# Keys of an attention stage reloaded from DRAM in four signalled groups of heads, with 8 KB rows

## The chip, the cores and the metric

The kernel runs on 8 cores of one Trainium2 chip. Each core computes the same chain of layers for one of two batch elements (cores 0 to 3 the first, 4 to 7 the second) and writes a quarter of the last layer's output columns. The metric is the time in device microseconds of the slowest core. Before the change it is 164.08 us, the median of 3 runs (162.9 to 164.49).

## The reference, cut to what matters

Six residual layers on `x` of 2 x 128 x 128, with a context of 2 x 2048 x 128. The change touches the fourth, an attention of 128 queries over 2048 context rows with 16 heads of 8 columns, float32:

```
q = split_heads(layernorm(x) @ wq_k + wq_b)            # 16 heads x 128 x 8
k = split_heads(ctx_1024 @ wk_k + wk_b)                # 16 heads x 2048 x 8
v = split_heads(ctx_1024 @ wv_k + wv_b)
logits = q @ k.T / sqrt(8) + (1 - mask) * -1e9         # per head, 128 x 2048
attn = softmax(logits) * group_prob
x = x + (attn @ v, heads joined) @ wo_k + wo_b
```

Ahead of it come an attention over the same context, a decayed memory and a mixture of eight small experts; behind it a causal self-attention and a soft mixture of 16 experts, whose weights (wg, wu, wd) are loaded during the fourth layer.

## The kernel before, in words

Everything is written out by hand, one instruction stream per engine, and semaphores order them. The keys are projected early (L909 to L911), for all heads at once: 128 partitions are 16 heads x 8 columns, 2048 context rows lie along the free dimension in two halves of 1024. A float32 key is kept as three bfloat16 parts that sum to it (`k_parts`, written at L382, L386 and L609).

For the scores a head's 8 columns must lie on partitions that the query's parts face. One score matmul contracts over 56 rows (`ROWS`): 8 rows with the third part, and 48 rows (`PARTS` x `REPEATED`) that hold the 16 rows of parts 0 and 1 three times each, one copy for each part of the query. Row 8 + 3i + r holds copy r of row i. The first half of the context lies on partitions 0 to 55 of the tile `keys`, the second on 64 to 119 (`TILE` = 64). SP makes this arrangement by way of DRAM. It issues six stores of `k_parts` to `k_dram` (L267, 256 KB each), waits for all (`k_saved`, L268), and loads from there (L269 to L276): for the heads 0 to 3 and then for the heads 4 to 15, for each half, three loads of 16 rows (one for each copy r, written to every third partition) and one of 8 rows. `by_head` (L217) is the order in DRAM: half, head, part, column, context row. One packet is a row of 1024 bfloat16, 2 KB. The two lots of heads have a semaphore each, `keys_in0` and `keys_in1`.

All loads and stores of the kernel are issued by SP, one after the other in one hardware queue. Ahead of the keys stand the inputs (L249 to L260); behind them the weights of the last layer, `wu`, `wd`, `bd` (L280 to L282) and `wg` (L287). Last come the biases (L291), two loads that write 16 KB rows to 64 partitions each.

PE runs `scores(i)` (L1012): four matmuls (L1027) into banks 0 to 3. `scores(0)` waits for `keys_in0`, `scores(4)` for `keys_in1`; each also waits until VectorE has masked the scores of the head before (`scores_masked`). VectorE adds the mask and takes the minimum (`mask_scores`, L720), ScalarE takes the exponential (L432), PE turns the 128 x 2048 weights in four quarters (`transpose_quarter`, L1046), VectorE (L730) and GpSimd (L346, by way of a copy of ScalarE, L441) multiply them by the group factors, and PE multiplies by the values (`weigh_values`, L1065). In the head loop (L1087) PE issues for head i: three quarters of the transposes of i, `scores(i + 2)`, the last quarter of i, and the values of an earlier pair. Heads 0 and 1 have their scores ahead of the loop, behind the spreading of the queries over the partitions (L1008, copied by ScalarE at L427). The last layer's logits are at L1138.

Of the kernel before, what the change touches and what calls it, by code (L numbers as in the profile page):

```python
# [24 lines left out]
HALF = T // 2  # L25
HEADS, DH = 16, 8
PARTS = 3
# [4 lines left out]
REPEATED = 2 * DH  # L32
ROWS = DH + PARTS * REPEATED
# [7 lines left out]
CAUSAL = 1e30  # L41
FAR = 3e38
PAIRS_OF_HEADS = HEADS // 2
FIRST_HEADS = 4

QUERY_GROUPS = ((0,), (1, 2, 3), (4, 5, 6, 7), (8, 9, 10, 11), (12, 13, 14, 15))
QUERY_BANKS = (3, 4, 5, 6, 7)
# [37 lines left out]
var_ready rstd_ready xn_ready xnt_psum xnt_ready  # L85
fold_src fold_psum fold_ready qp_psum qp_ready row_psum
mask1_ready s0_psum s0_masked s0_args s0_exp pt0_psum pt0_ready pt0_late o0_psum o0_ready y0_psum
kp_psum kp_first kp_left kp_second k_parts k_saved keys_in0 keys_in1 vp_psum v_copied v_ready
decay_exp decay_one decay_log rw_psum rw_ready v0_psum v0_ready st_psum sm_ready ro_psum
h0_psum rl_psum logits_max router_exp gelu0_ready hw_ready ht_psum ht_first ht_ready f0_psum  # L90
q1_psum q_parts qr_psum queries_ready
# [28 lines left out]
def build(nc, a, out, k_dram):  # L120
    with ExitStack() as ctx:
# [3 lines left out]
        s = {name: ctx.enter_context(nc.semaphore(name)) for name in SIGNALS}  # L125
# [19 lines left out]
        k_parts = saved[:, :].bitcast(BF16).rearrange("p (r t) -> p r t", r=PARTS)  # L145
# [3 lines left out]
        keys = keys_space[:, :].bitcast(BF16).rearrange("p (h t) -> p h t", h=HEADS)  # L149
# [63 lines left out]

        ps = ctx.enter_context(nc.psum_tensor("ps", [128, 8, 512], F32))


        by_head = k_dram.rearrange("a p d h t -> (a p d h t)").rearrange("(a h p d t) -> a h p d t", a=2, h=HEADS, p=PARTS, d=DH)  # L217

        def wide(slot):

            return ps[:, 2 * slot:2 * slot + 2, :].rearrange("p a n -> p (a n)")
# [25 lines left out]
        @block.sync  # L247
        def _(sp):
            sp.dma_start(start[:, :], a["start"]).then_inc(s["start_in"], 16)  # L249
            sp.dma_start(first[:, :], a["first"]).then_inc(s["first_in"], 16)  # L250
            for half in range(2):
                at = slice(half * HALF, (half + 1) * HALF)
                sp.dma_start(ctx_t[:, at], a["ctx_t"][:, at]).then_inc(s[f"ctxt_in{half}"], 16)
                sp.dma_start(mask0[:, at].bitcast(I32), a["mask0"][:, at]).then_inc(s[f"mask0_in{half}"], 16)
            sp.dma_start(ctx_r, a["ctx_r"]).then_inc(s["ctxr_in"], 16)
            sp.dma_start(se[:, :, :], a["slots"]).then_inc(s["slots_in"], 16)
            sp.dma_start(second[:, :], a["second"]).then_inc(s["second_in"], 16)
            sp.dma_start(third[:, :], a["third"]).then_inc(s["third_in"], 16)
            sp.dma_start(mask1[:, :].bitcast(I32), a["mask1"]).then_inc(s["mask1_in"], 16)
            sp.dma_start(g_t[:, :, :], a["g_t"]).then_inc(s["g_in"], 16)  # L260


            for half in range(2):
                sp.wait_ge(s["k_parts"], 2 * half + 2)
                at = slice(half * HALF, (half + 1) * HALF)
                for p in range(PARTS):
                    sp.dma_start(by_head[half, :, p], k_parts[:, p, at]).then_inc(s["k_saved"], 16)  # L267
            sp.wait_ge(s["k_saved"], 16 * 2 * PARTS)  # L268
            for n, heads in enumerate((slice(0, FIRST_HEADS), slice(FIRST_HEADS, HEADS))):  # L269
                for tile in range(2):  # L270
                    row = TILE * tile
                    for r in range(PARTS):
                        sp.dma_start(keys[row + DH + r:row + ROWS:PARTS, heads, :],  # L273
                                     by_head[tile, heads, 0:2].rearrange("h p d t -> (p d) h t")).then_inc(s[f"keys_in{n}"], 16)
                    sp.dma_start(keys[row:row + DH, heads, :],  # L275
                                 by_head[tile, heads, 2].rearrange("h d t -> d h t")).then_inc(s[f"keys_in{n}"], 16)  # L276

            sp.wait_ge(s["s0_masked"], 4)
            sp.wait_ge(s["k_parts"], 4)
            sp.dma_start(wu, a["wu"]).then_inc(s["wu_in"], 16)  # L280
            sp.dma_start(wd, a["wd"]).then_inc(s["wd_in"], 16)
            sp.dma_start(bd, a["bd"]).then_inc(s["bd_in"], 16)  # L282

            sp.wait_ge(s["kp_psum"], 4)
            sp.wait_ge(s["vp_psum"], 4)
            sp.wait_ge(s["o0_psum"], 1)
            sp.dma_start(wg, a["wg"]).then_inc(s["wg_in"], 16)  # L287

            sp.wait_ge(s["scores_psum"], HEADS)
            for j in range(2):  # L290
                sp.dma_start(bias[j * SLOTS:(j + 1) * SLOTS], a["bgu"][j].unsqueeze(0).to_broadcast([SLOTS, PAIRS, 2, F1]))\  # L291
                  .then_inc(s["bias_in"], 16)
            sp.wait_ge(s["out_ready"], 1)
            sp.dma_start(out, y_out[:, :]).then_inc(s["out_saved"], 16)
            sp.wait_ge(s["out_saved"], 16)
# [576 lines left out]
        def _(pe):  # L872
# [109 lines left out]
            for k in range(2):  # L982
                pe.wait_ge(s["hw_ready"], k + 1)
                for n in range(2):
                    at = (2 * k + n) * 128
# [26 lines left out]
            def scores(i):  # L1012

                if i == 0:
                    pe.wait_ge(s["keys_in0"], 16 * 2 * (PARTS + 1))
                    pe.wait_ge(s["v_copied"], 4)
                if i == FIRST_HEADS:
                    pe.wait_ge(s["keys_in1"], 16 * 2 * (PARTS + 1))
                for n, heads in enumerate(QUERY_GROUPS):
                    if i == heads[0]:  # L1020
                        pe.wait_ge(s["queries_ready"], n + 1)
                if i:
                    pe.wait_ge(s["scores_masked"], i)
                for half in range(2):
                    for tile in range(2):
                        rows = slice(TILE * tile, TILE * tile + ROWS)
                        ins = mm(ps[:, 2 * tile + half, :], queries[rows, i, :], keys[rows, i, half * 512:(half + 1) * 512],  # L1027
                                 start=True, stop=True)
                ins.then_inc(s["scores_psum"], 1)
# [49 lines left out]
            spread_queries(0)  # L1079
            spread_queries(1)  # L1080
            scores(0)
            for n in range(2, 5):
                spread_queries(n)
            scores(1)
            pe.wait_ge(s["queries_ready"], 4)
            keep_busy("first exponentials", 6)
            for i in range(HEADS):  # L1087
                for n in range(3):
                    transpose_quarter(i, n)
                if i % 2 == 0 and i >= 4:  # L1090
                    gather_heads(i // 2 - 2)
                if i + 2 < HEADS:
                    scores(i + 2)
                transpose_quarter(i, 3)
                if i >= 2:
                    weigh_values(i // 2 - 1, i % 2)
# [221 lines left out]
```

## Time and profile before

| | us |
|---|---|
| median of 3 runs (lowest, highest) | 164.08 (162.9, 164.49) |
| the profiled execution | 163.63 |
| its span on the slowest core, core 7 | 161.4 |
| spans of the eight cores | 156.6 to 161.4 |
| PE busy | 138.4 (86%) |
| VectorE busy | 110.9 (69%) |
| ScalarE busy | 89.3 (55%) |
| GpSimd busy | 54.8 (34%) |

The span runs from the first to the last instruction of a core; the time holds some microseconds around it. Busy shares are averages over stages that have different limits, so a busy PE does not say that the PE is the limit everywhere. The granted clock of the PE has two levels here, 2.4 GHz (1.00) and 1.2 GHz (0.50); a stretch that has seen both stands between.

### The profile page before, as it was taken

The page shows a single profiled execution, that of the slowest core. Times are in us where ns is not written, and L with a number is a line of the kernel's source. Part 1 is how long each engine was busy: PE and PEld are TensorE (multiplying, and loading weights), DVE is VectorE, ACT ScalarE, POOL GpSimd, SP SyncE. Part 2 cuts the span into 40 slices and gives each one's busy share as a digit, 9 for nine tenths or more (in the row PEclk, how much of TensorE's full clock was granted, in tenths as well). Part 3 has the DMA queues.
Part 4 walks back from the last instruction along what each step waited for, and adds up shares of the span by engine and source line. Part 5 has one row for each costly group of instructions (what it writes and reads, how often), then busy time and mean ns, then how long its engine had stood idle before and what let it go on. Part 6 is the DMA issues. An engine that isn't in the chain of part 4 may idle for free.

```text
span 161.4 us, 2872 instructions; the slowest of 8 cores (156.6 to 161.4 us)
## 1 busy us (share of the span) xinstructions
PE 138.4 (86%) x1088; PEld 94.2 (58%) x1088; DVE 110.9 (69%) x248; ACT 89.3 (55%) x147; POOL 54.8 (34%) x63
## 2 busy tenths in 40 slices
PE   7689797559689985199999999999998868999994
PEld 7543397448557853046666656666766757455553
DVE  1345568765665889057999999999664445798862
ACT  3440687817414769245887989898910312564340
POOL 5500000210119465333467676766694110000000
PEclk9969889995975599858999999999999997799997
DMA  7899998665899999799200000000796000000000
GB/s 134 170 374 294 324 339 311 220 196 132 181 147 160 137 173 131 224 408 335 93 0 4 0 0 0 6 2 0 154 236 138 0 0 0 0 0 4 0 2 4
DMA packets 5501, 20.31 MB, mean 126 GB/s; under 512 B 752, under 2 KB 1008, under 8 KB 4720
## 3 DMA queue, kind: packets, MB, share of 16 engines
q1 hardware_dynamic: 5488, 20.13, 50.1%
q8 instruction: 8, 0.13, 0.3%
q14 instruction: 5, 0.04, 0.1%
HBM read 18.54 MB, written 1.59 MB: 125 GB/s over the span
## 4 chain that ended last, share of the span: by engine, by line
PE 50%; DMA 22%; SPq 8%; DVE 7%; issue 6%; ACT 3%; POOL 1%; POOLq 0%; DVEq 0%
PE ps L1046 18%; DMA keys_space<-k_dram 13%; PE ps L1065 10%; DMA early<-in_mask 7%; SPq L273 5%; PE ps L1027 4%; PE ps L1161 4%; DMA k_dram<-saved 2%; PE ps L1143 2%; PE ps L1170 2%; PE ps L1138 2%; PE ps L1181 2%; SPq L275 1%; DVE lg L584 1%; PE ps L1212 1%
## 5 line engine op out<-in xcount | busy, mean ns | idle before, releaser
L346 POOL TENSOR_TENSOR weighted<-pc,g_t 128x512 f32<-128x512 f32 x30 | 37.8, 1280 | 27.6 <-ACT pc L441 27.6
L720 DVE CUSTOM_DVE_ANT_0 lg<-ps,mask 128x2048 f32<-128x2048 f32 x16 | 36.7, 2291 | 10.2 <-PE ps L1027 9.8
L1046 PE MATMUL ps<-start,lg 128*128 128x128 f32 x256 | 37.3, 294 | 0.9 <-ACT lg L432 0.9
L1046 PEld LDWEIGHTS ps<-start,lg 128*128 128x128 f32 x256 | 29.8, 149 | 13.6 <-issue 8.9
L432 ACT ACTIVATE lg<-lg,cols 128x2048 f32<-128x2048 f32 x16 | 32.1, 2007 | 8.5 <-DVE cols L720 8.5
L730 DVE TENSOR_TENSOR weighted<-ps,g_t 128x512 f32<-128x512 f32 x34 | 21.9, 684 | 3.5 <-PE ps L1046 3.5
L441 ACT ACTIVATE pc<-ps 128x512 f32<-128x512 f32 x30 | 16.3, 583 | 6.0 <-PE ps L1046 5.9
L310 POOL TENSOR_TENSOR rstd<-ve,minus_half 128x1 f32<-128x1 f32 x6 | 3.7, 613 | 43.5 <-DVE ve L535 43.5
L1065 PE MATMUL ps<-weighted,v 128*32 128x256 f32 x256 | 17.6, 400 | 0.0
L1027 PE MATMUL ps<-keys_space,queries 56*128 56x512 bf16 x64 | 11.1, 431 | 5.1 <-DMA keys_space<-k_dram 4.6
L883 PE MATMUL ps<-ones 128*128 128x128 f32 x80 | 14.0, 326 | 1.0 <-POOL ones L312 1.0
L883 PEld LDWEIGHTS ps<-ones 128*128 128x128 f32 x80 | 12.7, 239 | 1.8 <-POOL ones L312 1.0
L1065 PEld LDWEIGHTS ps<-weighted,v 128*32 128x32 f32 x256 | 7.1, 112 | 5.9 <-issue 2.6
L373 ACT ACTIVATE lg<-lg,cols 128x512 f32<-128x512 f32 x4 | 3.2, 803 | 7.6 <-DVE cols L594 7.6
L427 ACT ACTIVATE queries<-ps 128x512 bf16<-128x512 f32 (+2 forms) x5 | 2.6, 510 | 7.8 <-PE ps L1008 7.8
L1027 PEld LDWEIGHTS ps<-keys_space,queries 56*128 56x128 bf16 x64 | 1.9, 97 | 8.1 <-DMA keys_space<-k_dram 4.8
L502 ACT ACTIVATE weighted<-ps 128x256 f32<-128x256 f32 x8 | 3.1, 382 | 5.6 <-PE ps L1170 5.6
L878 PE MATMUL ps<-start,xn 128*128 128x128 f32 x6 | 2.0, 328 | 4.6 <-DVE xn L539 4.6
L906 PE MATMUL ps<-context,t 128*128 128x512 f32 x8 | 5.3, 822 | 0.5 <-DMA context<-in_ctx_t 0.5
L1008 PE MATMUL ps<-q_split,spread 32*128 32x128 bf16 x48 | 4.8, 303 | 0.5 <-DVE q_split L695 0.3
L1161 PE MATMUL ps<-context,lg 128*64 128x256 f32 x32 | 5.1, 395 | 0.0
L1008 PEld LDWEIGHTS ps<-q_split,spread 32*128 32x128 bf16 x48 | 4.0, 137 | 1.8 <-issue 1.1
(236 smaller groups left out, 211.3 us busy)
## 6 DMA issues: line engine op xcount, KB each, us to landing
keys_space<-k_dram SPq DMA_DIRECT2D x6, 384.0 KB
early<-in_wu SPq DMA_DIRECT2D x1, 2048.0 KB, 25.3
context<-in_wg SPq DMA_DIRECT2D x1, 2048.0 KB, 31.8
keys_space<-in_bgu SPq DMA_DIRECT2D x2, 1024.0 KB, 10.9
k_dram<-saved SPq DMA_DIRECT2D x6, 256.0 KB, 3.3
context<-in_ctx_t SPq DMA_DIRECT2D x2, 512.0 KB, 8.4
early<-in_mask SPq DMA_DIRECT2D x2, 512.0 KB, 9.8
context<-in_ctx_r SPq DMA_DIRECT2D x1, 1024.0 KB, 12.7
```

The lines of the kernel that those rows point to most:

```text
L273: sp.dma_start(keys[row + DH + r:row + ROWS:PARTS, heads, :], by_head[tile, heads, 0:2].rearrange("h p d t -> (p d) h t")).then_inc(s[f"ke ...
L346: pool.tensor_tensor(weights[i // 2 % 2][:, 4 * q:4 * q + 4, i % 2, :], pc[:, n % COPIES, :].rearrange("p (c n) -> p c n", c=4), g_t[:, 4 ...
L432: act.activation(ring[i % 3], ring[i % 3], ACT.Exp, bias=mn[:, i % 3:i % 3 + 1], scale=-1.0, accum_out=den1[:, i:i + 1]).then_inc(s["exp_r ...
L441: act.activation(pc[:, n % COPIES, :], ps[:, BANK[i, q], :], ACT.Copy).then_inc(s["pt_copied"], 1)
L720: dve.tensor_tensor_reduce(ring[i % 3], ps[:, 0:4, :].rearrange("p a n -> p (a n)"), mask1[:, :], 1.0, FAR, ALU.add, ALU.min, mn[:, i % 3: ...
L730: dve.tensor_tensor(weights[i // 2 % 2][:, 4 * q:4 * q + 4, i % 2, :], ps[:, BANK[i, q], :].rearrange("p (c n) -> p c n", c=4), g_t[:, 4 * ...
L883: mm(ps[:, bank, 0:128], ones[:, :], ones[:, :], start=True, stop=True)
L1008: ins = mm(ps[:, QUERY_BANKS[n], j * N:(j + 1) * N], spread[rows, r, j, :], q_split[rows, r, :], start=(r == 0), stop=(r == PARTS - 1))
L1027: ins = mm(ps[:, 2 * tile + half, :], queries[rows, i, :], keys[rows, i, half * 512:(half + 1) * 512], start=True, stop=True)
L1046: ins = tp(ps[:, bank, n * 128:(n + 1) * 128], ring[i % 3][:, c * 128:(c + 1) * 128], ident)
L1065: ins = mm(ps[32 * j:32 * j + 32, VALUE_BANKS[g], 0:256], v[:, c, 32 * (i // 4):32 * (i // 4) + 32], weights[g % 2][:, c, :, :].rearrange( ...
L1161: ins = mm(ps[64 * j:64 * j + 64, bank + p % 2, 0:F1], slots_t[:, 2 * p + j, :], weight[:, 2 * p + j, :], start=True, stop=True)
```

## The change

The order in DRAM becomes that in which `k_dram` is declared: half, part, column, head, context row. The rows of neighbouring heads of one part and column lie side by side, so a group of four heads is a run of 8 KB. The 16 heads are loaded in four groups of four, each with its own semaphore; `scores` waits for the group at its first head (0, 4, 8, 12). A group takes two loads for each half: one of 48 rows, whose source is the 16 rows of parts 0 and 1 as the outermost dimension with three copies of each (a step of zero) inside, and one of 8 rows. Row 8 + 3i + r still holds copy r of row i. The stores keep their size and their 2 KB rows.

```diff
-FIRST_HEADS = 4
+KEY_GROUPS = ((0, 1, 2, 3), (4, 5, 6, 7), (8, 9, 10, 11), (12, 13, 14, 15))
...
-        by_head = k_dram.rearrange("a p d h t -> (a p d h t)").rearrange("(a h p d t) -> a h p d t", a=2, h=HEADS, p=PARTS, d=DH)
...
                 for p in range(PARTS):
-                    sp.dma_start(by_head[half, :, p], k_parts[:, p, at]).then_inc(s["k_saved"], 16)
+                    sp.dma_start(k_dram[half, p].rearrange("d h t -> h d t"), k_parts[:, p, at]).then_inc(s["k_saved"], 16)
             sp.wait_ge(s["k_saved"], 16 * 2 * PARTS)
-            for n, heads in enumerate((slice(0, FIRST_HEADS), slice(FIRST_HEADS, HEADS))):
+            for n, group in enumerate(KEY_GROUPS):
+                heads = slice(group[0], group[-1] + 1)
                 for tile in range(2):
                     row = TILE * tile
-                    for r in range(PARTS):
-                        sp.dma_start(keys[row + DH + r:row + ROWS:PARTS, heads, :],
-                                     by_head[tile, heads, 0:2].rearrange("h p d t -> (p d) h t")).then_inc(s[f"keys_in{n}"], 16)
-                    sp.dma_start(keys[row:row + DH, heads, :],
-                                 by_head[tile, heads, 2].rearrange("h d t -> d h t")).then_inc(s[f"keys_in{n}"], 16)
+                    sp.dma_start(keys[row + DH:row + ROWS, heads, :],
+                                 k_dram[tile, 0:2, :, heads].rearrange("p d h t -> (p d) h t").unsqueeze(1)
+                                 .to_broadcast([REPEATED, PARTS, len(group), HALF]))\
+                      .then_inc(s[f"keys_in{n}"], 16)
+                    sp.dma_start(keys[row:row + DH, heads, :], k_dram[tile, 2, :, heads]).then_inc(s[f"keys_in{n}"], 16)
...
                 if i == 0:
-                    pe.wait_ge(s["keys_in0"], 16 * 2 * (PARTS + 1))
                     pe.wait_ge(s["v_copied"], 4)
-                if i == FIRST_HEADS:
-                    pe.wait_ge(s["keys_in1"], 16 * 2 * (PARTS + 1))
+                for n, heads in enumerate(KEY_GROUPS):
+                    if i == heads[0]:
+                        pe.wait_ge(s[f"keys_in{n}"], 16 * 2 * 2)
```

On SP, between the stores to `k_dram` and the load of `wu` (tile `early`), the program before has these 16 loads of keys; a shape is partitions x heads x elements:

```order
L267 DMA k_dram<-saved 16x8x1024 x2
L273 DMA keys_space<-k_dram 16x4x1024 [waits k_saved]
L273 DMA keys_space<-k_dram 16x4x1024 x2
L275 DMA keys_space<-k_dram 8x4x1024
L273 DMA keys_space<-k_dram 16x4x1024 x3
L275 DMA keys_space<-k_dram 8x4x1024
L273 DMA keys_space<-k_dram 16x12x1024 x3
L275 DMA keys_space<-k_dram 8x12x1024
L273 DMA keys_space<-k_dram 16x12x1024 x3
L275 DMA keys_space<-k_dram 8x12x1024
L280 DMA early<-in_wu 128x4096 [waits k_parts,s0_masked]
```

The changed program has at the same place four times this pair for each of two halves, also 16 loads; the first two pairs, one group of heads, and what stands at the end:

```order
L264 DMA k_dram<-saved 16x8x1024 x2
L270 DMA keys_space<-k_dram 48x1x4096 [waits k_saved]
L274 DMA keys_space<-k_dram 8x4096
L270 DMA keys_space<-k_dram 48x1x4096
L274 DMA keys_space<-k_dram 8x4096
...
L278 DMA early<-in_wu 128x4096 [waits k_parts,s0_masked]
```

The count of loads stays, the last twelve heads are split over three groups, and a row has become one run of 4096 elements.

On PE, the first score matmul of the heads 4 and 8 in the program before (`keys_in1` is waited for at head 4):

```order
L1027 MATMUL ps<-keys_space,queries 128x512 [waits scores_masked,queries_ready,keys_in1]
L1027 MATMUL ps<-keys_space,queries 128x512 x3
...
L1027 MATMUL ps<-keys_space,queries 128x512 [waits scores_masked,queries_ready]
L1027 MATMUL ps<-keys_space,queries 128x512 x3
```

The same two heads in the changed program:

```order
L1025 MATMUL ps<-keys_space,queries 128x512 [waits scores_masked,queries_ready,keys_in1]
L1025 MATMUL ps<-keys_space,queries 128x512 x3
...
L1025 MATMUL ps<-keys_space,queries 128x512 [waits scores_masked,queries_ready,keys_in2]
L1025 MATMUL ps<-keys_space,queries 128x512 x3
```

No instruction of PE has moved; head 4 now waits for its own group, and head 8 has a wait of its own (head 12 likewise, for `keys_in3`).

## Rows read from the trace of the kernel before

**Rows 1.** Spans and mean granted PE clock of three of the eight cores.

```profile
core 5: 159.8 us, clock 0.947
core 6: 156.6 us, clock 0.918
core 7: 161.4 us, clock 0.905
```

**Rows 2.** The chain that ended last, core 7: start us, us, what.

```profile
36.32 0.62 SPq L273
...
47.43 21.52 DMA keys_space<-k_dram
68.99 1.03 PE ps L1027 x4
```

**Rows 3.** Timeline of core 7 (start us, us, instruction, [idle before]) and PE's longest wait.

```profile
48.67 0.28 ACT L427 ACTIVATE queries<-ps 128x128 bf16<-128x128 f32 x1 [5.21 <-PE ps L1008]
...
49.09 0.83 PE L1027 MATMUL ps<-keys_space,queries 56*128 56x512 bf16 x4
...
61.00 2.28 DVE L720 CUSTOM_DVE_ANT_0 lg<-ps,mask 128x2048 f32<-128x2048 f32 x1
...
62.07 1.63 PE L1046 MATMUL ps<-start,lg 128*128 128x128 f32 x12 [0.84 <-ACT lg L432]
...
68.99 1.03 PE L1027 MATMUL ps<-keys_space,queries 56*128 56x512 bf16 x4 [5.30 <-DMA keys_space<-k_dram]
...
70.07 2.29 DVE L720 CUSTOM_DVE_ANT_0 lg<-ps,mask 128x2048 f32<-128x2048 f32 x1 [5.58 <-PE ps L1027]
```

**Rows 4.** PE's timeline on core 7, scores of head 5 and 15, the last layer's logits.

```profile
74.49 0.60 PE L1027 MATMUL ps<-keys_space,queries 56*128 56x512 bf16 x4
...
111.43 0.60 PE L1027 MATMUL ps<-keys_space,queries 56*128 56x512 bf16 x4
...
134.21 3.38 PE L1138 MATMUL ps<-t,se_t 128*128 128x128 f32 x16 [0.51 <-DVE t L789]
```

**Rows 5.** PE's timeline on core 6, scores of heads 4, 5 and 15, logits.

```profile
67.73 0.61 PE L1027 MATMUL ps<-keys_space,queries 56*128 56x512 bf16 x4 [2.72 <-DMA keys_space<-k_dram]
...
71.31 0.61 PE L1027 MATMUL ps<-keys_space,queries 56*128 56x512 bf16 x4
...
108.27 0.60 PE L1027 MATMUL ps<-keys_space,queries 56*128 56x512 bf16 x4
...
131.05 2.05 PE L1138 MATMUL ps<-t,se_t 128*128 128x128 f32 x16 [0.50 <-DVE t L789]
```

**Rows 6.** Stretches, core 7: us; busy PE, PEld, DVE, ACT, POOL; PEclk, DMA share, GB/s.

```profile
54.00:58.00 4.00, 4.00 (x24) 3.28 (x24) 3.99 (x6) 2.93 (x4) 1.81 (x1) 0.73 1.09 130
...
66.00:70.00 4.00, 1.01 (x5) 0.17 (x5) 0.00 (x0) 0.00 (x0) 1.24 (x1) 0.55 0.67 241
70.00:74.00 4.00, 4.00 (x31) 2.40 (x30) 2.57 (x3) 2.20 (x2) 1.27 (x1) 0.59 1.06 433
...
118.00:120.00 2.00, 2.00 (x34) 1.31 (x36) 1.85 (x4) 0.29 (x1) 2.00 (x3) 1.00 1.20 262
```

**Rows 7.** SP's queue on core 7: start us, us, line, transfer.

```profile
43.91 3.48 SPq L273 DMA_DIRECT2D keys_space<-k_dram  x3
47.43 1.20 SPq L275 DMA_DIRECT2D keys_space<-k_dram  x1
48.74 0.37 SPq L280 DMA_DIRECT2D early<-in_wu  x1
```

**Rows 8.** DMA issues of the page: count, KB each, us to landing.

```profile
k_dram<-saved SPq DMA_DIRECT2D x6, 256.0 KB, 3.3
```

**Rows 9.** PE's timeline, scores of head 4 on core 5 and on core 2.

```profile
67.45 1.03 PE L1027 MATMUL ps<-keys_space,queries 56*128 56x512 bf16 x4 [6.18 <-DMA keys_space<-k_dram]
...
66.84 0.61 PE L1027 MATMUL ps<-keys_space,queries 56*128 56x512 bf16 x4 [3.25 <-DMA keys_space<-k_dram]
```

More of the change, by code:

```diff
@@ L87 @@
 mask1_ready s0_psum s0_masked s0_args s0_exp pt0_psum pt0_ready pt0_late o0_psum o0_ready y0_psum
-kp_psum kp_first kp_left kp_second k_parts k_saved keys_in0 keys_in1 vp_psum v_copied v_ready
+kp_psum kp_first kp_left kp_second k_parts k_saved keys_in0 keys_in1 keys_in2 keys_in3 vp_psum v_copied v_ready
 decay_exp decay_one decay_log rw_psum rw_ready v0_psum v0_ready st_psum sm_ready ro_psum
```

## The prediction

> **What bounds the kernel now.** I read the spans of all cores first: they run from 156.6 (core 6) to 161.4 us (core 7), and the kernel's time is that of the slowest [rows 1]. Then the chain that ended last, on core 7. In it stands one long piece that is no work of an engine: from the issue of the last transfer of keys, 21.5 us of "DMA keys_space<-k_dram" until 68.99, when a score matmul starts. The issues of the keys began at 36.32 [rows 2]. Next come the waits of the PE and the timeline around that matmul [rows 3]. The reader should see three things there:
> - The scores of head 0 start at 49.09, right behind the copy of the queries (48.67 + 0.28 = 48.95). They were not waiting for keys, so the first four heads' keys had landed by then.
> - The PE finishes the transposes of head 2 at 62.07 + 1.63 = 63.70 and then stands for 5.30 us until the keys of heads 4 to 15 are in. The mask of head 3, which the same matmul also needs, is done by 63.28 (61.00 + 2.28). Keys alone are late.
> - VectorE stands for 5.58 us behind the PE. Nothing else of that stage has work that can go on.
>
> Last, the head loop behind the wait, on two cores. On core 7 scores 4 to scores 5 take 74.49 - 68.99 = 5.50 us, and from scores 5 to scores 15 it is 111.43 - 74.49 = 36.94 [rows 4]. On core 6 they take 71.31 - 67.73 = 3.58 and 108.27 - 71.31 = 36.96 [rows 5]. The loop is the same; what differs is the granted clock: after its 5.3 us of idleness core 7 shows 0.55 and then 0.59 of full speed, thus most of the time the lower level, 1.2 GHz [rows 6]. Core 6 stood for only 2.72 us. So a wait for keys costs its own length and up to 5.50 - 3.58 = 1.92 us of slow matmuls behind it.
>
> **The change part by part.** Work of the compute engines: none is added or removed; PE gets two more semaphore waits (heads 8 and 12). Bytes of keys: the same, 2 halves x 56 rows x 16 heads x 2 KB = 3584 KB. Issues on SP: 16 before and 16 after. Today they take from 36.32 to 48.74, three of the long ones 3.48 us together, an ordinary one about 0.6 [rows 2, 7]. At 0.6 each the 16 would end near 46, so the weights behind them on SP's queue (wu, wd, bd, wg) go out up to 2.7 us earlier. They are first used by the PE in the mixture, beyond 134 us [rows 4]; nothing comes of it. The six saves stay six of 256 KB with 2 KB rows; only their place in DRAM moves. They land in 3.3 us today [rows 8]. I leave that, between 0 and 3.3 us more (a doubling); even 3.3 stays under the slack found below.
>
> *The landing of a group.* Today 3584 KB land between 36.3 and 69.0, in 32.7 us, with the weights' packets already among them. The trace shows no landing of a single part, so I divide evenly: a quarter takes 8.2 us, and the groups would be in at 44.5, 52.7, 60.8 and 69.0. The check on that is head 0: its quarter was in by 49.09 at the latest. Even if a quarter took all of 12.8 us (36.3 to 49.1), the second would be in at 61.9.
>
> How would 8 KB packets and the new order of rows alter the rate? Call f the new time of landing over the old. In the keys' stretch the DMA moves 130 GB/s at a share of 1.09; with 16 KB rows over all partitions it moves 433 at a share of 1.06; and with 16 KB rows into one half of the partitions at a time (the biases) 262 at 1.20 [rows 6]. The biases are nearest in form. If packet size were all, f would be 130/262 = 0.5. If the place in SBUF sets the rate, f = 1, since each transfer still writes the same 48 or 8 partitions of one half. If the new pitch in DRAM hurts, above 1; for the bound I take 2, the distance from the biases' 262 to the keys' 130 applied once more. I take f = 1, the row of the keys themselves, and show next that the end doesn't depend on it between 0.5 and 1.56.
>
> The Trainium skill bears on this choice ("SBUF — State Buffer", section "Door 1: The DMA port swizzle"): the lower 64 partitions reach only 8 of the 16 ports. By it the 56 rows of a tile reach 8 ports unevenly whatever the packets' size, so f stays near 1 and the 8 KB rows by themselves bring little; the sum would be the same. That the 64-partition biases stay at 262 where 128 partitions reach 433 agrees.
>
> *What each group has as slack.* Head 0 is wanted at 49.09: the first group is in at 44.5, 4.6 us of slack. Scores 4 are wanted at 63.69: slack 11.0. Scores 5 then come at 63.69 + 3.58 = 67.27, and a head costs 36.94/10 = 3.69, so scores 8 are wanted at 78.4 (slack 17.5) and scores 12 at 93.1 (slack 24.1). Group 1 becomes late only from f = 27.4/16.4 = 1.67, group 0 from 12.8/8.2 = 1.56.
>
> *The sum.* Core 7: -5.30 (the wait) - 1.92 (the slow clock behind it) = -7.22, and 161.4 becomes 154.2. What is late next at scores 4 is nothing of the DMA: PE is free at 63.70 and the mask of head 3 in at 63.28. Core 6 loses only 2.72, having lost no clock, but its PE comes free latest: 67.73 - 2.72 = 65.01 [rows 5]. It ends at 156.6 - 2.7 = 153.9. The others are free between 61.3 (core 5: 67.45 - 6.18) and 63.6 (core 2: 66.84 - 3.25) [rows 9], so with the same loop they end no later than core 7. Now the tail: from scores 15 to the end core 7 takes 161.4 - 111.43 = 50.0, core 6 156.6 - 108.27 = 48.3. The difference shows in the slot logits: 3.38 us against 2.05 for the same 16 matmuls [rows 4, 5], a fall of the clock that comes or doesn't with the phase. If core 6 draws the long tail it ends at 65.01 + 3.58 + 36.96 + 50.0 = 155.6. The slowest core thus lies between 154.2 and 155.6; I take 154.8, a gain of 6.6. The profiled run took 163.63 us, 2.2 more than its span; 154.8 + 2.2 = 157.0. The median of the three runs, 164.08, is 0.3% above the profiled one, which I keep: 157.2.
>
> **The rivals.**
> *Clock not given back.* The wait goes, but some core shows a low clock in the loop or tail anyway. For it: core 7 has 0.59 in 70 to 74 and core 5, too, loses clock after its wait [rows 6, 9]. Against: core 6 runs at full level through its loop [rows 5]. Only the wait is then gained on the latest cores: core 7 at 161.4 - 5.3 = 156.1, or core 6 at 155.6 + 1.9 slow matmuls = 157.5 at the worst; between them and with 2.2 + 0.4 about 159.4.
> *The groups' signals come no earlier.* If the part that fills the queue last (the 8-row transfers) holds each group back until all is nearly in, or if the pieces of a group interleave, scores 4 would still start near 69: 164.1. For it: only the landing of everything is seen in the trace. Against: head 0 had its quarter by 49.09 [rows 3].
> *Slower: the landing takes twice as long.* The place is the reads of k_dram. Today the 16 rows of one transfer lie side by side, 32 KB of one head; after the change they lie 32 KB apart, and one queue reads the same row thrice. With f = 2 the groups land at 52.7, 69.0, 85.4 and 101.7. Head 12 then starts at 101.7, where it starts at 111.43 - 3 x 3.69 = 100.4 today: 1.3 later, and a slow clock behind that wait as now, 1.9. That is 164.1 + 3.2, about 167. It decides from f = (100.4 - 36.3)/32.7 = 1.96; between 1.56 and there the gain shrinks. For it: no row shows a pitched read of this kind. Against: all loads with rows of 8 KB or more in the page run faster than the keys [rows 6].
> The Trainium skill has a rule in this direction ("DMA: Bandwidth & Descriptors", section "Latency and other measured facts"): row pitches in HBM that are large powers of two can halve the rate. Its lowest pitch, at full rate, is 512 KB, sixteen times this one's 32 KB, so it gives the rival its size and little of its chance; no run here shows it.
>
> **How the numbers follow.** The forecast, all waits for keys gone with the clock given back: 0.80, 157.2, by itself 156.0 to 158.8. Clock not given back: 0.10, 159.4. Signals no earlier: 0.05, 164.1. Slower: 0.05, 167. The range 155.4 to 160.8 takes in the forecast, the clock rival and a lengthening of f up to some 1.8; its lower end lies 0.6 under the forecast's own, for runs in which core 6 isn't late in the part before the scores. A measurement of this kernel tells about 1% (1.6 us) from no change: faster 0.90, within 1% 0.05, slower 0.05.
>
> **What would show it.** Right: on every core the scores of head 0 start right behind the copy of the queries (near 46.5 to 49.1), no wait of PE for keys_space is left at heads 4, 8 and 12, scores 4 start between 61 and 65, and scores 4 to 5 take 3.6. SP's 16 issues end near 46. The landing itself I expect near 69 for the last group; if the DMA rate in the keys' stretch instead rises to 200 GB/s or over, packet size was the limit, with the same end. Wrong: a wait for keys before head 0 (group 0 slow), one at heads 8 or 12 (the slower rival), or scores 4 still near 69.

## The result and the profile after

The changed kernel takes 155.70 us, the median of 4 runs (154.23 to 156.5), against 163.49 us before (4 runs, 162.84 to 164.49): ratio 0.951, 95% interval 0.942 to 0.960, a gain of 7.8 us. Forecast were 157.2 us, range 155.4 to 160.8. Some executions of every kernel run in a second, slower state: the ratios and intervals here leave them out, while the profiles of one_wait, side_blocks and before_warm were taken in it.

The spans of the profiled execution (155.63 us), where [rows 1] has three of those before:

```profile
core 0: 153.0 us, clock 0.922
core 1: 152.7 us, clock 0.933
core 2: 153.6 us, clock 0.967
core 3: 150.6 us, clock 0.959
core 4: 152.5 us, clock 0.955
core 5: 152.2 us, clock 0.932
core 6: 153.2 us, clock 0.922
core 7: 151.1 us, clock 0.944
```

Core 2 is the slowest now. The longest waits of its PE (us in total, times, longest), in the view whose top line on core 7 was the 5.3 us for keys before [rows 3]:

```profile
PE ps L876 <- DVE xn L537: 4.6, 6, 1.3
PE ps L904 <- DMA context<-in_ctx_t: 2.6, 2, 2.2
PE ps L909 <- DVE cols L582: 1.7, 1, 1.7
```

No wait for keys is left, on this core or on any of the eight. The timeline of its PE has, in place of the matmul that started at 68.99 behind 5.30 us of idleness on core 7 [rows 3] and at 66.84 on core 2 [rows 9], this (scores of head 4, of head 5, of head 15, and the last layer's logits):

```profile
63.03 0.61 PE L1025 MATMUL ps<-keys_space,queries 56*128 56x512 bf16 x4
...
66.62 0.61 PE L1025 MATMUL ps<-keys_space,queries 56*128 56x512 bf16 x4
...
103.56 0.60 PE L1025 MATMUL ps<-keys_space,queries 56*128 56x512 bf16 x4
...
126.37 2.98 PE L1136 MATMUL ps<-t,se_t 128*128 128x128 f32 x16 [0.51 <-DVE t L787]
```

From scores 4 to scores 5 it takes 3.59 us, where the cores before took 3.58 to 6.37, and from scores 5 to scores 15 36.94 as before. The stretches of core 2 (columns as in [rows 6]):

```profile
50.00:54.00 4.00, 2.38 (x17) 1.56 (x15) 3.21 (x5) 3.00 (x4) 4.00 (x2) 0.77 0.99 186
54.00:58.00 4.00, 4.00 (x19) 2.83 (x18) 2.94 (x6) 2.58 (x3) 1.81 (x2) 0.50 1.06 209
58.00:62.00 4.00, 3.52 (x25) 2.62 (x24) 4.00 (x5) 3.27 (x5) 1.40 (x3) 0.87 0.95 178
62.00:66.00 4.00, 4.00 (x42) 2.59 (x41) 4.00 (x5) 3.46 (x5) 3.07 (x3) 1.00 1.02 424
```

On this core the clock is mostly at its upper level from 58 on and wholly from 62, where core 7 showed 0.55 to 0.59 in 66 to 74 before [rows 6]. And the step of the DMA rate to over 400 GB/s, which marks the end of the keys and stood in core 7's stretch from 70 before [rows 6], has moved to 62: the keys land earlier too. So the change has two parts that could each have removed the wait, the signals and the landing. The experiments take them apart.

### The profile page after: what moved, and what is told of

Read it like the earlier page. It is cut to its first block, busy times and chain, and to the rows that moved or that the text cites. A ratio compares the mean times of both kernels' runs of the same rounds, so it can differ in the third digit from the quotient of the medians.

```text
span 152.7 us, 2872 instructions; the slowest of 8 cores (150.6 to 153.6 us)
## 1 busy us (share of the span) xinstructions
PE 137.6 (90%) x1088; PEld 94.7 (62%) x1088; DVE 110.5 (72%) x248; ACT 88.6 (58%) x147; POOL 54.8 (36%) x63
## 4 chain that ended last, share of the span: by engine, by line
PE 61%; DVE 11%; issue 8%; ACT 8%; DMA 7%; SPq 1%; POOL 1%; POOLq 0%; DVEq 0%
PE ps L1044 19%; PE ps L1063 10%; DMA early<-in_mask 7%; PE ps L1025 5%; PE ps L1159 4%; DVE lg L718 3%; PE ps L1006 2%; PE ps L957 2%; ACT lg L371 2%; PE ps L1136 2%; PE ps L1168 2%; PE ps L1179 2%; PE ps L1141 2%; PE ps L1210 1%; PE ps L977 1%
## 5 line engine op out<-in xcount | busy, mean ns | idle before, releaser
L1044 PE MATMUL ps<-start,lg 128*128 128x128 f32 x256 | 35.4, 283 | 1.2 <-ACT lg L430 1.2
L1044 PEld LDWEIGHTS ps<-start,lg 128*128 128x128 f32 x256 | 27.9, 142 | 13.2 <-issue 6.6
L1063 PE MATMUL ps<-weighted,v 128*32 128x256 f32 x256 | 16.7, 384 | 0.0
L1025 PE MATMUL ps<-keys_space,queries 56*128 56x512 bf16 x64 | 10.4, 407 | 0.0
L957 PEld LDWEIGHTS ps<-second,context 128*128 128x128 f32 x32 | 5.7, 263 | 1.0 <-issue 1.0
L904 PE MATMUL ps<-context,t 128*128 128x512 f32 x8 | 5.9, 898 | 0.0
L957 PE MATMUL ps<-second,context 128*128 128x128 f32 x32 | 5.8, 348 | 0.0
L478 ACT ACTIVATE lg<-ps,cols 128x128 f32<-128x128 f32 x4 | 1.4, 367 | 6.5 <-DVE cols L793 6.5
```

The source lines that it names most:

```text
L957: ins = mm(ps[:, q, n * 128:(n + 1) * 128], ctx_t[:, t:t + 128], w["wv1"], start=True, stop=True)
L1044: ins = tp(ps[:, bank, n * 128:(n + 1) * 128], ring[i % 3][:, c * 128:(c + 1) * 128], ident)
L1063: ins = mm(ps[32 * j:32 * j + 32, VALUE_BANKS[g], 0:256], v[:, c, 32 * (i // 4):32 * (i // 4) + 32], weights[g % 2][:, c, :, :].rearrange( ...
```

## The experiments

**Markers.** To see when a group is in, SP issues a tiny load behind a wait for its semaphore. The first stands ahead of the weights' loads, the others behind `wg`, where SP has nothing else to do.

```diff
+            sp.wait_ge(s["keys_in0"], 64)
+            sp.dma_start(mark[:, 0:16], a["start"][:, 0:16]).then_inc(s["marked"], 16)
             sp.wait_ge(s["s0_masked"], 4)
...
             sp.dma_start(wg, a["wg"]).then_inc(s["wg_in"], 16)
+            sp.wait_ge(s["keys_in1"], 64)
+            sp.dma_start(mark[:, 16:32], a["start"][:, 0:16]).then_inc(s["marked"], 16)
```

> The changed kernel with four tiny loads (8 KB each) issued by SP, each behind a wait for one group's semaphore: the first ahead of the weights' loads, the others behind wg. Their start times in SP's queue show when a group is in (the first no earlier than about 46, when SP has issued all keys). Theory (each group lands early enough, the time itself unchanged by the markers): ratio to before 0.95 as in the changed kernel; groups in at about 45 (hidden), 51, 57 and 62, with the DMA rate stepping up to some 400 GB/s at 62. Rival (the keys land at the old pace, f = 1): 52.7, 60.8 and 69.0. Rival (the groups interleave): three markers close together at the end.

Ratio to before 0.9535 (0.9464 to 0.9607), as the changed kernel's. SP's queue on core 2:

```profile
35.78 0.60 SPq L271 DMA_DIRECT2D keys_space<-k_dram  x1
...
44.27 0.48 SPq L275 DMA_DIRECT2D keys_space<-k_dram  x1
44.79 0.37 SPq L278 DMA_DIRECT2D mark<-in_start  x1
...
50.45 0.33 SPq L291 DMA_DIRECT2D mark<-in_start  x1
56.76 0.33 SPq L293 DMA_DIRECT2D mark<-in_start  x1
62.52 0.33 SPq L295 DMA_DIRECT2D mark<-in_start  x1
```

The first marker follows the last issue at once: group 0 was in by 44.8, perhaps earlier. Over the eight cores the four stand at 44.6 to 46.2, 49.7 to 52.4, 56.0 to 59.0 and 61.0 to 65.1. The groups land one after the other and evenly, some 6 us apart.

**Only the groups.** Old order in DRAM, old loads, four semaphores.

```diff
-            for n, heads in enumerate((slice(0, FIRST_HEADS), slice(FIRST_HEADS, HEADS))):
+            for n, group in enumerate(KEY_GROUPS):
+                heads = slice(group[0], group[-1] + 1)
```

> Only the grouping: old order in DRAM, old loads of 16 rows with 2 KB packets, but four groups with a semaphore each (32 loads in place of 16), and the four markers. Theory A (the signals' grouping is the whole gain): no wait for keys at head 4, group 1 in at 53 to 58, time as the changed kernel within 1% (ratio 0.95). Theory B (the faster landing is what gains): a wait at head 4 stays, ratio 0.97 to 1.0. SP's issues will take 32 x 0.6 = 19 us, so the last group is issued only at 55; its landing should be near 69, wanted at 93.

Ratio 0.9525 (0.9429 to 0.962): the whole gain, with 2 KB packets and the old order in DRAM. But the last marker stands at 58.7 to 60.7 on the eight cores, ahead of scores 4 (61.9 to 64.8). On core 2 (the last marker, then scores 4):

```profile
59.68 0.33 SPq L297 DMA_DIRECT2D mark<-in_start  x1
```

```profile
62.95 0.61 PE L1037 MATMUL ps<-keys_space,queries 56*128 56x512 bf16 x4
```

By these times even a single signal would have done. Theory A was told too simply; the landing had become faster as well, and in this kernel the weights are issued only at 54 to 57. Both parts count.

**Only the new loads.** New order, merged loads, long packets, two lots.

```diff
-KEY_GROUPS = ((0, 1, 2, 3), (4, 5, 6, 7), (8, 9, 10, 11), (12, 13, 14, 15))
+KEY_GROUPS = ((0, 1, 2, 3), (4, 5, 6, 7, 8, 9, 10, 11, 12, 13, 14, 15))
```

> Only the new order in DRAM and the new loads: two lots of heads (0 to 3, 4 to 15) with two semaphores, 8 loads, packets of 8 KB and 24 KB, and two markers. The wait for keys_in1 at head 4 ends when everything is in. Theory A (grouping is what gains, landing at f = 0.8): in at 62 to 63, which is just about when scores 4 are wanted (61 to 64.5), so 0 to 1.5 us of wait is left and the ratio is 0.95 to 0.965. Theory A with f = 1: in at 69, the wait stays at 3 to 6 us, ratio 0.99 to 1.0. Theory B (packets set the rate, f = 0.5): in at 53, no wait, 0.95.

Ratio 1.004 (1.000 to 1.008): nothing gained. The first theory's 62 to 63 was wrong; everything was in at 66.4 to 68.1, and the wait at head 4 stood as before:

```profile
68.09 1.03 PE L1031 MATMUL ps<-keys_space,queries 56*128 56x512 bf16 x4 [5.17 <-DMA keys_space<-k_dram]
```

That is core 2, which waited 3.25 us in the profile before [rows 9]. Longer packets, fewer issues and the new order, put in together, gain nothing by themselves.

**The new order and 8 KB packets, but three loads for the 48 rows as before.**

```diff
-                    sp.dma_start(keys[row + DH:row + ROWS, heads, :],
-                                 k_dram[tile, 0:2, :, heads].rearrange("p d h t -> (p d) h t").unsqueeze(1)
...
+                    for r in range(PARTS):
+                        sp.dma_start(keys[row + DH + r:row + ROWS:PARTS, heads, :],
+                                     k_dram[tile, 0:2, :, heads].rearrange("p d h t -> (p d) h t")).then_inc(s[f"keys_in{n}"], 16)
```

> The new order in DRAM and packets of 8 KB, four groups, but the 48 rows in three loads of 16 rows each as before (every third partition), 32 loads in all, and the markers. It differs from groups_only in the packets' size and the order in DRAM alone, and from marks_after in the form of the loads alone. If packets of 2 KB were what made the landing slow, the last group is in near 62 as with the merged loads and the DMA rate in 50 to 58 is 185 to 205 GB/s; if the form (three neighbouring partitions to one queue, fewer issues) does it, 66 to 69 and 130 to 160 GB/s. The time: within 1% of the changed kernel either way, as each group has slack.

Ratio 0.960 (0.951 to 0.969). Over the eight cores the last marker stood at 59.2 to 61.8; in groups_only, with 2 KB packets in the same 32 loads, at 58.7 to 60.7. The rates in 46 to 54 on core 2 were 197 and 180 GB/s, in groups_only 179 and 163. So with 8 KB packets the rate was a tenth higher and the end the same. But this pair can't show that packets are no matter to the landing: in both kernels SP issues its last load of keys only at 53 to 56, which holds back the end. The pair weights_late and loads_weights_late below is free of that. The expectation compared with marks_after; there the weights go out 10 us sooner, and its last group is 2.5 to 2.9 us later on the mean of the cores than in either.

**The weights behind the keys.** The kernel before, but the weights are issued only when the keys are in; then the same on the new loads in two lots.

```diff
+            sp.wait_ge(s["keys_in1"], 16 * 2 * (PARTS + 1))
             sp.wait_ge(s["s0_masked"], 4)
             sp.wait_ge(s["k_parts"], 4)
             sp.dma_start(wu, a["wu"]).then_inc(s["wu_in"], 16)
```

> The kernel before, with one wait more on SP: the last layer's weights (wu, wd, bd, wg) are issued only when all keys are in (keys_in1). Order in DRAM, loads, packets and the two lots of heads are those of before. Theory W (the weights that stand behind the keys are moved at the same time and make the keys' last part land late, 69 in place of about 60): the wait at head 4 shrinks from 3 to 6 us to 0, SP issues wu at 59 to 61, and the time falls to that of the changed kernel (ratio 0.95 to 0.965). Theory G (only the signal for each group gains): keys in at 66 to 69 as before, ratio 1.00.

Ratio 0.978 (0.970 to 0.987), between the two theories. The keys were in at 63.4 to 65.3 (the issue of wu), where they held the PE until 66.6 to 69.0 before, and 0.9 to 3.1 us of wait were left. So transfers that stand behind in the queue do slow those ahead, by 3.3 us here on the mean of the cores. The stretches of core 2, whose wu went out at 63.39, show what is left of the keys before that:

```profile
54.00:58.00 4.00, 4.00 (x26) 2.78 (x25) 2.94 (x6) 3.17 (x4) 1.22 (x1) 0.72 0.87 124
58.00:62.00 4.00, 2.67 (x20) 1.58 (x19) 4.00 (x5) 3.07 (x4) 1.91 (x3) 1.00 0.45 88
62.00:66.00 4.00, 3.10 (x33) 1.69 (x32) 3.24 (x5) 3.10 (x4) 3.11 (x3) 1.00 0.46 123
```

The share falls to 0.45 in 58 to 62: about half of the time of the DMA engines, 7 of 16, goes into keys there. In the kernel before the share is 1.00 to 1.20 over the cores in that stretch, with weights in the free time, beside the keys' last part. Which engines run dry no run shows. An estimate from the loads' shapes: if a load of 8 rows keeps only eight engines busy, these carry 256 of the keys' 3584 KB each and the other eight 192, so the others are done after three quarters of the 28.6 us from 34.8 to 63.4, near 56, about where the share falls.

> The same edit on the new loads in two lots (without markers). loads_only had its keys in at 66 to 68. Theory W: wu is issued at 58 to 61, no or under 1 us of wait at head 4, ratio 0.95 to 0.965. Theory G or that the long packets (24 KB) are slow by themselves: wu issued at 66 to 68, ratio 1.00.

Ratio 0.984 (0.978 to 0.990), keys in at 64.0 to 66.3. That is no earlier than with the old loads, 0.6 us later on the mean: rows of 8 and 24 KB in 8 loads, issued by 42, land no faster than rows of 2 KB in 16.

**The signal without an early end.** Old loads in lots of 4, 4 and 8 heads.

```diff
+KEY_GROUPS = ((0, 1, 2, 3), (4, 5, 6, 7), (8, 9, 10, 11, 12, 13, 14, 15))
```

> Old order in DRAM and old loads (2 KB packets, 16 rows), in lots of heads 0 to 3, 4 to 7 and 8 to 15 with a semaphore each (24 loads), and three markers. SP is busy with issues until about 51.5, so the weights go out 3 us later than in the kernel before and 4 us earlier than in groups_only; everything is in near 62 to 66 by the pace of the runs so far. Theory G (the signal is enough): no wait at head 4 although the last lot lands after scores 4 are wanted on most cores, ratio 0.95 to 0.965. Theory W alone (only the end of the landing counts): a wait of 0 to 3 us stays at head 4, ratio 0.965 to 0.99.

156.68 us, median of 4 runs (three at 156.5 to 156.7, one at 160.47), against 163.46 for the kernel before beside it, so about 0.96, without an interval. No core waits for keys. On core 0 the last lot came 1.6 us after scores 4 had begun (63.11):

```profile
53.76 0.43 SPq L293 DMA_DIRECT2D mark<-in_start  x1
64.74 0.33 SPq L295 DMA_DIRECT2D mark<-in_start  x1
```

The like holds, by 0.1 to 2.2 us, for seven of the eight cores (last marker 63.0 to 64.7, scores 4 at 61.0 to 63.4). There the signal of the second lot alone avoids a wait. But cutting the lot has moved the landing too: before, all keys were in only at 66.6 to 69.0. No run has signals for each lot with the landing as late as before, so what the signals alone would be worth at that landing was not measured.

**The new landing without the signals.** The changed kernel with markers, and one wait for the rest:

```diff
-                    if i == heads[0]:
+                    if i == (4 if n else 0):
                         pe.wait_ge(s[f"keys_in{n}"], 16 * 2 * 2)
```

> The changed kernel with the markers, but scores 4 wait for all three remaining groups at once, so the signals of the groups 2 and 3 are not used; loads and landing are those of marks_after, where the last group was in at 62.5 to 65.1. Scores 4 are wanted at 60 to 65. So a wait of 0 to 4 us at head 4 is left on each core, on top of it a slow clock where it is long: ratio 0.96 to 0.98, against 0.9535 with the signals. If it is 0.955 or less, the new landing alone would do and the signals are for nothing; if it is 1.00, the landing gives nothing.

Ratio 0.965 (0.956 to 0.974), against 0.951 to 0.954 with the signals, though the intervals overlap. The last marker was at 59.9 to 65.4; on six cores scores 4 began 0.2 us behind it, as on core 0 here, and three cores (1, 3, 7) stood for 2.1 to 2.5 us and took 5.1 to 5.2 from scores 4 to 5.

```profile
62.74 0.33 SPq L295 DMA_DIRECT2D mark<-in_start  x1
```

```profile
62.92 0.61 PE L1035 MATMUL ps<-keys_space,queries 56*128 56x512 bf16 x4 [0.51 <-issue]
```

Landing faster seems to be worth most of the gain, as it happens to end just when scores 4 are wanted; the signals take the rest and the dependence on that luck.

**Two tries at why a load's place and order matter.**

```diff
-                    sp.dma_start(keys[row + DH:row + ROWS, heads, :],
+                    sp.dma_start(keys[tile:96:2, heads, :],
...
-                    sp.dma_start(keys[row:row + DH, heads, :], k_dram[tile, 2, :, heads]).then_inc(s[f"keys_in{n}"], 16)
+                    sp.dma_start(keys[96 + tile:112:2, heads, :], k_dram[tile, 2, :, heads]).then_inc(s[f"keys_in{n}"], 16)
```

> The changed kernel with the same loads (same source rows, packets, bytes and count), but the 48 rows of a half go to every second partition of 0 to 95 and its 8 rows to every second of 96 to 111, so that each load writes both sides of the partitions; scores contract over 48 rows. The keys are thus in the wrong places and the 8 rows of the third part are left out of the scores. Theory P (the place in SBUF sets the landing's rate): a quarter to a half faster, last group in by 50 to 55, and the DMA rate in 50 to 54 at 300 GB/s or over. Theory D (reads of DRAM or the packets set it): last group near 62 as in the changed kernel, 185 to 205 GB/s. The time is that of the changed kernel within 1% under both.

157.08 us, 2 runs (0.960, 0.949 to 0.972). The last group was in at 55.2 to 58.7, 5.8 us before marks_after on the mean (3.3 to 8.0 by core). Core 2, with the rate where the changed kernel has 186 and 209 at the same share:

```profile
50.00:54.00 4.00, 4.00 (x35) 2.96 (x31) 2.38 (x3) 3.45 (x5) 4.00 (x2) 0.50 1.03 261
54.00:58.00 4.00, 4.00 (x26) 3.26 (x25) 3.48 (x6) 2.93 (x5) 0.07 (x1) 0.72 0.98 336
```

Same source rows, same packets, same count: the place in SBUF sets a good part of the landing's rate. It fell short of the 300 GB/s that I asked for in the first stretch, so it isn't all. For the time it is worth nothing here, as each group had slack already.

> one_wait with another order of the same 16 loads: group 0 for both sides of the partitions, then the groups 1, 2 and 3 for the first side, then the three for the second side. Packets, loads, bytes and issue count are unchanged; scores 4 wait for everything, as in one_wait, where the last was in at 59.9 to 65.4 (six of eight cores 62.5 to 63.1). Theory S (a long run of loads to one side is what makes large lots land slowly, since queues that run ahead still write to the same side): last in at 66 to 69 as with the two lots of loads_only, ratio 0.99 to 1.005. Rival (the length of the packets or the size of a load is what was slow in loads_only): last in at 61 to 65 as in one_wait, ratio 0.96 to 0.97.

```diff
-            for n, group in enumerate(KEY_GROUPS):
-                for tile in range(2):
+            for n, tile in ((0, 0), (0, 1), (1, 0), (2, 0), (3, 0), (1, 1), (2, 1), (3, 1)):
```

Ratio 0.981 (0.970 to 0.992), but the last marker was at 62.6 to 65.9, 1.0 us later than in one_wait on the mean and not the 66 to 69 of theory S, which can explain 1 of some 4 us at most. Its ratio has no place in either expectation, and its two latest cores (scores 4 at 65.1 and 66.1, right behind the last marker) show a wait as one_wait has it. Why a lot of twelve heads in long loads ends some 4 us later than three groups of four stays open.

**The copies as the outermost dimension.**

```diff
-                                 k_dram[tile, 0:2, :, heads].rearrange("p d h t -> (p d) h t").unsqueeze(1)
-                                 .to_broadcast([REPEATED, PARTS, len(group), HALF]))\
+                                 k_dram[tile, 0:2, :, heads].rearrange("p d h t -> (p d) h t").unsqueeze(0)
+                                 .to_broadcast([PARTS, REPEATED, len(group), HALF]))\
```

> The changed kernel with the three copies as the outermost dimension of the source and the 16 rows inside (row 8 + 16r + i holds copy r of row i; the spreading of the queries is laid out to match, so the same is computed). If a load is shared out over the queues by its outermost dimension, three copies can fill only 3 of 16 queues: at the best rate per queue that the trace shows (433/16 = 27 GB/s) 3 queues move 81 GB/s, thus 3.1 MB take at least 39 us, last group at 76 or later, first at 47 or later; at 8 to 12 GB/s per queue as the keys show today it is 90 to 130 us and the kernel takes 200 us or more. If the order of the dimensions doesn't matter: 155 to 157 us, markers as in marks_after.

165.44 us, 2 runs, ratio 1.011 (0.999 to 1.024): the gain is gone. The wait has moved to head 0 (6.8 to 10.9 us over the cores), and the DMA engines are mostly idle. On core 2, with the marker of the last group:

```profile
55.89 1.03 PE L1035 MATMUL ps<-keys_space,queries 56*128 56x512 bf16 x4 [9.35 <-DMA keys_space<-k_dram]
```

```profile
97.78 0.33 SPq L295 DMA_DIRECT2D mark<-in_start  x1
```

```profile
50.00:54.00 4.00, 0.00 (x0) 0.00 (x0) 0.00 (x0) 0.00 (x0) 3.17 (x2) 0.50 0.19 63
54.00:58.00 4.00, 2.11 (x19) 1.31 (x21) 0.93 (x1) 0.00 (x0) 0.00 (x0) 0.50 0.24 80
```

A share of 0.19 is 3 of 16. In both stretches that is 21 GB/s for each busy engine (63 over 3.0, 80 over 3.8), in later ones (58 to 70) up to 24.5; the 16 together at 433 and a share of 1.06 [rows 6] make 25.5. The Trainium skill has this rule ("DMA: Bandwidth & Descriptors", section "Why a DMA increments its semaphore by 16 and not by 1"): a transfer uses the largest number of engines up to 16 that divides the outermost dimensions of both sides; the trace agrees. The last group was in at 96.4 to 99.5 over the cores. On core 2 that is 61.8 us after the first issue, between the expectation's 39 at the best rate and its 90 to 130; the kernel took 165 us and not the 200 that went with the latter. No head behind head 0 waited for its keys. The rows also show that reads of 8 KB from k_dram at its 32 KB pitch are not slow in themselves: an engine moves 21 to 24.5 GB/s with them when little else is under way.

**Is the slow clock behind the wait the wait's doing?** The kernel before, with matmuls into a free bank while PE waits:

```diff
                 if i == FIRST_HEADS:
+                    pe.wait_ge(s["scores_masked"], i)
+                    for _ in range(16):
+                        mm(ps[:, 0, 0:128], ones[:, :], ones[:, :], start=True, stop=True)
                     pe.wait_ge(s["keys_in1"], 16 * 2 * (PARTS + 1))
```

> The kernel before with 16 filler matmuls of 128 columns on PE between the wait for the mask of head 3 and the wait for keys_in1, thus inside the 5 us in which PE stands. Theory (the idle time costs a slow clock behind it, up to 1.9 us a core): PE's wait for keys shrinks to 0.5 to 2 us, the keys' landing stays, scores 4 to scores 5 take 3.6 to 3.9 us in place of 5.0 to 6.4, and the time falls by 1 to 2.5 us (ratio 0.985 to 0.994). Rival (the clock is no matter of the wait; the 1.9 us are something else in the first heads): scores 4 to 5 stay at 5.0 to 6.4 and the ratio is 1.00.

Ratio 0.989 (0.978 to 0.999). On cores 0 to 3 scores 4 to scores 5 take 3.58 to 3.59 us, where they took 4.99 to 6.31 before. Core 2, whose keys came 1.0 us later than in the profile before and whose head 5 started 0.5 earlier (71.99 before):

```profile
62.63 3.74 PE L1020 MATMUL ps<-ones 128*128 128x128 f32 x32
67.87 0.60 PE L1030 MATMUL ps<-keys_space,queries 56*128 56x512 bf16 x4 [1.50 <-DMA keys_space<-k_dram]
...
71.45 0.61 PE L1030 MATMUL ps<-keys_space,queries 56*128 56x512 bf16 x4
```

On these four cores 0 to 1.6 us of wait were left behind the fillers. On cores 4 to 7 it was 1.8 to 2.8 us, and there scores 4 to 5 took 5.12 to 5.21, on core 6 even longer than the 3.58 before:

```profile
67.23 0.61 PE L1030 MATMUL ps<-keys_space,queries 56*128 56x512 bf16 x4 [2.14 <-DMA keys_space<-k_dram]
...
72.42 0.61 PE L1030 MATMUL ps<-keys_space,queries 56*128 56x512 bf16 x4
```

So the expected 3.6 to 3.9 us came on four of eight cores. The slow clock goes with the idleness that is left: where the fillers took most of it away the matmuls were fast. The time fell by the ratio's 1.1%, 1.8 us, with an interval from 0.1 to 3.6 us, without moving a byte.

## Why the prediction was right, and where its terms were off

- *What bounds the kernel.* Held. Every variant in which PE found its keys whenever it wanted them gained 4 to 5%; every one that left a wait gained less, or nothing.
- *The wait and the clock behind it.* Held: no wait for keys on any core, 3.58 to 3.59 us from scores 4 to 5 on all eight. before_warm shows the second term by itself, on the four cores where little wait was left. The clock rival, at 0.10, didn't happen.
- *Who ends last.* The mechanism held. Core 2 is 63.03 (scores 4) + 3.59 + 36.94 + 50.0 (the long tail) = 153.6. Mis-sized was the latest freeing of PE: I carried core 6's 65.0 over; it was 64.2 at most, on a core (0) with the short tail. Forecast for the slowest span were 154.8; it was 153.6, and that is 1.2 of the 1.5 us of error. The rest lies outside the span: 2.0 in place of 2.2, and a median that lay 0.1 us above the profiled run instead of the 0.2 that I had added (a full 0.3% would have been 0.5).
- *The landing.* This term was off. I took f = 1 from the row of the keys; the groups came at up to 44.8, 50.5, 56.8 and 62.5 on core 2, not 44.5, 52.7, 60.8 and 69.0. From the first issue at 35.8 that is 26.7 us against 32.7, f = 0.82 (against the same core's 31.3 before, 0.86). The 130 GB/s that I took for the keys before was core 7's, the lowest of the eight in 54 to 58; the others had 156 to 172. It did no harm, since the sum was shown to hold from 0.5 to 1.56. But the reason that I gave for f = 1 hid something: today's end of the keys was not the rate of the keys alone. Weights issued behind them took part of the engines' time, some 3 us (weights_late), and the long second lot cost another 4 or so (groups_only against weights_late, marks_after against loads_only); the cause of that is open. Packet size, the other end of my bounds, made no landing earlier (loads_weights_late against weights_late, loads_only against before). The sign that I had given for it misleads: the rate in 54 to 58 did reach 200 GB/s on four of the eight cores (152 to 221), while loads_only, with rows of 8 and 24 KB, had 91 to 155 there.
- *The port rule.* The Trainium skill ("SBUF — State Buffer", section "Door 1: The DMA port swizzle") has the lower 64 partitions on 8 of the 16 ports, from which I had that the long rows alone bring little. loads_only (1.004) agrees, and both_sides shows that the place does count, with 261 against 186 GB/s.
- *The slower rival.* It didn't happen: the reads at a 32 KB pitch did no harm. What does make the landing nearly twice as slow is the order of the copies: outermost, they leave 3 of 16 engines, the last group is in 61.8 us after the first issue (f = 1.9) and the kernel ends at 165.4. That this is near the rival's 167 is in part luck, as its wait was to be at head 12 and stands at head 0.
- *"Signals come no earlier".* Excluded by the markers: even steps of about 6 us.
- *The signs.* SP's issues ended at 44.4 to 46.5, near the 46 forecast. Scores 4 started at 60.1 to 64.2, on one core (3) below the 61 to 65 forecast.

## What to carry to other kernels

When a consumer takes a buffer piece by piece, let it wait piece by piece, and check each piece's landing against the time at which it is wanted; cutting the second lot and signalling its parts made this kernel 4 to 5% faster, while longer packets and fewer issues made nothing. When a repeated (step 0) dimension goes into a load, keep a long dimension outside it: with 16 rows outside, the engines' share was 0.95 to 1.06, with three copies outside it 0.19 to 0.24. And look at what stands behind a critical transfer in the same queue: it isn't free.

## What the runs showed of the hardware that I had not expected

- Loads queued behind others slowed them: with the weights held back the keys were in at 63.4 to 65.3 instead of 66.6 to 69.0.
- The same 3.67 MB in loads of four heads land some 4 us sooner than with twelve heads to a load (58.7 to 60.7 in groups_only, against 63.4 to 65.3 in weights_late; in both the weights are held back for all or most of the time). With the weights right behind, marks_after has 61.0 to 65.1 against 66.4 to 68.1 in loads_only. The cause is open; the order of the sides explains 1 us at most (side_blocks).
- A transfer spread over three engines blocks SP as well: an issue that takes 0.5 us otherwise took up to 7.2 us in copies_outermost, and the weights went out at 66 to 69 in place of 45 to 47 in marks_after. Two rows of SP's queue there, core 2:

```profile
47.99 6.82 SPq L275 DMA_DIRECT2D keys_space<-k_dram  x1
...
66.99 2.05 SPq L281 DMA_DIRECT2D early<-in_wu  x1
```

- A wait of some 2 us costs nothing behind it or 1.5 us at once. In weights_late the cores that stood for 0.9 to 1.6 us took 3.58 to 3.59 us from scores 4 to 5, those that stood for 2.0 to 3.1 us 5.1 to 5.2; core 6 of the kernel before stood for 2.72 us and took 3.58.
